# Causal softmax attention: packing the diagonal score blocks of a head group into ten steps instead of twelve

## The edit

The steps of a half become: whole 512-column blocks as before; then one step in which each head's 384-column and 128-column diagonal blocks lie in one bank under one exponential; then one step in which the 256-column blocks of two heads share a bank, so that it has two units, not four. A group has 10 steps and 36 units, where it had 12 steps and 48 exponentials. The 32 `max` items are spread by units over the first 7 steps (26 units), where they were spread over the first 9 (36 units); `row` is in step 7, where it was in step 9. `AFTER` and `BEFORE` are laid out again over the shorter groups: `count` and `slots` move from group 0 into group 1, and the projections `q`, `k`, `v0`, `v1` from the end of group 1 to the start of group 2. Every score, mask and weigh-in matmul is still done, with the same columns.

```diff
+            KH = HALF // P
+            STEPS, HALF_END = [], []
+            for qh in range(NH):
+                d = qh * KH
+                for kt in range(d + 1):
+                    STEPS.append((qh, [[(j, kt, 0)] for j in range(HG)]))
+                STEPS.append((qh, [[(j, d + 1, 0), (j, d + 3, HALF - P)] for j in range(HG)]))
+                STEPS.append((qh, [[(j, d + 2, 0), (j + 1, d + 2, HALF // 2)] for j in range(0, HG, 2)]))
+                HALF_END.append(len(STEPS) - 1)
+            NSTEP = len(STEPS)
+            UNITS = [len(units) for _, units in STEPS]
+            FILL = NSTEP - 3
...
-            AFTER = {(0, 2): ["wvT"], (0, 3): ["wo", "stats"], (0, 4): ["root"], (0, 5): ["norm"], (0, 6): ["xeT"],
-                     (0, 7): ["logits"], (0, 8): ["exp"], (0, 9): ["top"], (0, 10): ["count"], (0, 11): ["slots"],
-                     (1, 0): ["gate", "gate"], (1, 1): ["gate", "gate"], (1, 2): ["gate", "gate"],
-                     (1, 3): ["gate", "gate", "index"]}
-            BEFORE = {(1, 4): ["stats"], (1, 5): ["root"], (1, 6): ["norm"], (1, 7): ["xT"], (1, 8): ["q"], (1, 9): ["k"],
-                      (1, 10): ["v0"], (1, 11): ["v1"]}
+                     (0, 7): ["logits"], (0, 8): ["exp"], (0, 9): ["top"], (1, 0): ["count"], (1, 1): ["slots", "gate"],
+                     (1, 2): ["gate", "gate"], (1, 3): ["gate", "gate"], (1, 4): ["gate", "gate"], (1, 5): ["gate", "index"]}
+            BEFORE = {(1, 6): ["stats"], (1, 7): ["root"], (1, 8): ["norm"], (1, 9): ["xT"], (2, 0): ["q"], (2, 1): ["k"],
+                      (2, 2): ["v0"], (2, 3): ["v1"]}
+            MAX_AT = [MAXES * sum(UNITS[:n]) // sum(UNITS[:FILL]) for n in range(FILL + 1)]
...
+                    def scores(g, n, u):
+                        qh, units = STEPS[n]
                         pe.wait_ge(exp_done, S_.step())
                         ps = psS[:, (S_.pos - 1) % 3, :]
+                        for j, kt, c in units[u]:
+                            hd = g * HG + j
+                            q0 = max(kt * P, qh * HALF)
+                            w = (qh + 1) * HALF - q0
+                            diag = kt * P >= qh * HALF
+                            last = nc.tensor.matmul(ps[:, c:c + w], k_stack[:, hd, kt * P:(kt + 1) * P],
+                                                    q_stack[:, hd, q0:q0 + w], start=True, stop=not diag)
+                            if diag:
+                                last = nc.tensor.matmul(ps[:, c:c + P], identB[:], mask_kq[:], start=False, stop=True)
                         last.then_inc(s_full, 1)
...
-                        pe.wait_ge(exp_done, b * S_PER + (g * len(GROUPS) + n) * HG + HG + 3)
-                        for j in range(HG):
+                        pe.wait_ge(exp_done, b * S_PER + units_to(g, n) + 3)
+                        pieces = [(j, kt, u * HALF + c) for u, unit in enumerate(units) for j, kt, c in unit]
+                        for j, kt, c in sorted(pieces, key=lambda piece: piece[1]):
+                            q0 = max(kt * P, qh * HALF)
+                            w = (qh + 1) * HALF - q0
                             last = nc.tensor.matmul(psO[j * VW:(j + 1) * VW, q0 - qh * HALF:HALF],
-                                                    v_aug[:, kt, g * HG + j, :], probs[:, n % 2, j, 0:w],
-                                                    start=kt == 0, stop=q0 + P == (qh + 1) * HALF)
+                                                    v_aug[:, kt, g * HG + j, :], probs[:, n % 2, c:c + w],
+                                                    start=kt == 0, stop=n in HALF_END)
                         last.then_inc(pv_done, 1)
...
-                                for j in range(HG):
+                                for u in range(UNITS[n]):
                                     act.wait_ge(s_full, S_.step())
-                                    nc.scalar.activation(probs[:, n % 2, j, 0:w], psS[:, (S_.pos - 1) % 3, 0:w], ACT.Exp,
-                                                         scale=SCALE).then_inc(exp_done, 1)
+                                    nc.scalar.activation(probs[:, n % 2, u * HALF:(u + 1) * HALF], psS[:, (S_.pos - 1) % 3, :],
+                                                         ACT.Exp, scale=SCALE).then_inc(exp_done, 1)
```

More of the change, by code:

```diff
@@ L122, in build @@
             v_next = sb("v_next", [P, NT, D])
-            probs = sb("probs", [P, 2, HG, HALF])
+            probs = sb("probs", [P, 2, HG * HALF])
             row_max = sb("row_max", [P, HG * NT])
@@ L154, in build @@
             rw_full, xe_free = sem("rw_full"), sem("xe_free")
-            GROUPS = [(qh, kt) for qh in range(NH) for kt in range((qh + 1) * HALF // P)]
-            FILL = len(GROUPS) - 3
+            KH = HALF // P
[9 more added lines that the diff above has]
+            UNITS = [len(units) for _, units in STEPS]
+            UNITS_PER_G = sum(UNITS)
+            FILL = NSTEP - 3
             MAXES = HG * NT
-            S_PER = NG * len(GROUPS) * HG
+            S_PER = NG * UNITS_PER_G
             D_PER = NG * (MAXES + 1 + NH) + 5 + 5
@@ L162, in build, with units_to @@
             EARLY = HG - 1
+            def units_to(g, n):
+                return g * UNITS_PER_G + sum(UNITS[:n + 1])
             AFTER = {(0, 2): ["wvT"], (0, 3): ["wo", "stats"], (0, 4): ["root"], (0, 5): ["norm"], (0, 6): ["xeT"],
-                     (0, 7): ["logits"], (0, 8): ["exp"], (0, 9): ["top"], (0, 10): ["count"], (0, 11): ["slots"],
-                     (1, 0): ["gate", "gate"], (1, 1): ["gate", "gate"], (1, 2): ["gate", "gate"],
-                     (1, 3): ["gate", "gate", "index"]}
-            BEFORE = {(1, 4): ["stats"], (1, 5): ["root"], (1, 6): ["norm"], (1, 7): ["xT"], (1, 8): ["q"], (1, 9): ["k"],
-                      (1, 10): ["v0"], (1, 11): ["v1"]}
+                     (0, 7): ["logits"], (0, 8): ["exp"], (0, 9): ["top"], (1, 0): ["count"], (1, 1): ["slots", "gate"],
[3 more added lines that the diff above has]
+            MAX_AT = [MAXES * sum(UNITS[:n]) // sum(UNITS[:FILL]) for n in range(FILL + 1)]
             DEPS1 = 77
@@ L177, in d_items @@
                     items.append(("out", b, g - 1, NH - 1) if g > 0 else ("out", b - 1, NG - 1, NH - 1))
-                if n == FILL - 4:
+                if n == HALF_END[0] + 2:
                     items.append(("out", b, g, 0))
@@ L182, in d_items @@
                     if n < FILL:
-                        items += [("max", b2, g2, i) for i in range(MAXES * n // FILL, MAXES * (n + 1) // FILL)]
+                        items += [("max", b2, g2, i) for i in range(MAX_AT[n], MAX_AT[n + 1])]
                     if n == FILL:
@@ L254, in reload @@
                         def reload(g):
-                            sp.wait_ge(s_full, (NG * b + g + 1) * (len(GROUPS) * HG))
+                            sp.wait_ge(s_full, (NG * b + g + 1) * UNITS_PER_G)
                             load_stack(b + 1, g)
@@ L430, in scores @@
                         last.then_inc(s_full, 1)
                     def weigh_group(b, g, n):
[L434 to L437, removed]
+                        qh, units = STEPS[n]
+                        if n in (0, HALF_END[0] + 1):
                             pe.wait_ge(o_free, b * (NG * NH) + NH * g + qh + 1)
-                        pe.wait_ge(exp_done, b * S_PER + (g * len(GROUPS) + n) * HG + HG + 3)
@@ L458, in batch @@
                             pe.wait_ge(max_in, (NG * b + g + 1) * 16)
-                            for n in range(len(GROUPS)):
+                            for n in range(NSTEP):
                                 items = d_items(b, first, last, g, n)
-                                for j in range(EARLY):
-                                    scores(g, n, j)
-                                    for it in items[j:j + 1]:
+                                for u in range(EARLY):
+                                    if u < UNITS[n]:
+                                        scores(g, n, u)
+                                    for it in items[u:u + 1]:
                                         item(*it)
@@ L467, in batch @@
                                 elif g > 0:
-                                    weigh_group(b, g - 1, len(GROUPS) - 1)
+                                    weigh_group(b, g - 1, NSTEP - 1)
                                 elif not first:
-                                    weigh_group(b - 1, NG - 1, len(GROUPS) - 1)
-                                scores(g, n, EARLY)
+                                    weigh_group(b - 1, NG - 1, NSTEP - 1)
+                                for u in range(EARLY, UNITS[n]):
+                                    scores(g, n, u)
                                 for it in items[EARLY:]:
@@ L474, in batch @@
                         if last:
-                            weigh_group(b, NG - 1, len(GROUPS) - 1)
+                            weigh_group(b, NG - 1, NSTEP - 1)
```

(21 more changed lines are left out.)

## What the kernel has to compute

```python
qvk = (h @ Wqvk).reshape(b, s, 3, H, HD)
q, v, k = (qvk[:, :, 0], qvk[:, :, 1], qvk[:, :, 2])
scores = jnp.einsum('bshi,bthi->bsth', q, k)
mask = jnp.where(jnp.arange(s)[None, :] > jnp.arange(s)[:, None], jnp.float32(-jnp.inf), jnp.float32(0.0))
scores = scores + mask[None, :, :, None]
scores = scores / math.sqrt(d)
weights = jax.nn.softmax(scores, axis=2)
wv = jnp.einsum('bsth,bthi->bshi', weights, v).reshape(b, s, d)
return wv @ Wo
```

## The kernel as it stood

| what | value |
|---|---|
| median of 3 runs | 2501.38 us (2491.93 to 2505.28) |
| the profiled execution's own time | 2512.13 us |
| its span in the profile | 2510.2 us |
| granted TensorE clock, mean of the span | 0.817 |
| PE (TensorE) busy | 1862.6 us, 74% |
| DVE (VectorE) busy | 1511.7 us, 60% |
| ACT (ScalarE) busy | 1212.3 us, 48% |
| POOL (GpSimd) busy | 814.1 us, 32% |

### Its profile

The page is one execution under the profiler, slowest core; times in us unless marked ns, Lnnn a source line. Parts: engine busy times, 40 slices in busy tenths (PEclk is TensorE's granted clock), DMA queues, the critical chain, the costliest instruction groups (busy, mean ns, idle before and its releaser), DMA issues. The chain is left out here.

```text
span 2510.2 us, 38128 instructions
## 1 busy us (share of the span) xinstructions
PE 1862.6 (74%) x11633; PEld 1209.7 (48%) x11633; DVE 1511.7 (60%) x2664; ACT 1212.3 (48%) x5446; POOL 814.1 (32%) x654
## 2 busy tenths in 40 slices
PE   1888878976887781066528888888888888788787
PEld 1333333332333231045417676677776677677722
DVE  4766567658757635022257777777777777776422
ACT  0244423542453360010057776767776777677322
POOL 3000006300720451710434444554444554443100
PEclk8688857876898795575569999998889999899977
DMA  3302002200210000024200000000000000000000
GB/s 97 84 22 70 20 1 85 41 21 1 73 39 2 1 1 0 0 74 138 72 9 5 1 1 1 2 1 1 2 2 1 1 1 1 1 2 1 4 16 17
DMA packets 71468, 57.47 MB, mean 23 GB/s; under 512 B 38636, under 2 KB 62895, under 8 KB 68963
## 3 DMA queue, kind: packets, MB, share of 16 engines
q1 hardware_dynamic: 54114, 48.46, 7.4%
q0 software_dynamic: 17152, 6.55, 1.3%
HBM read 52.51 MB, written 31.46 MB: 33 GB/s over the span
## 5 line engine op out<-in xcount | busy, mean ns | idle before, releaser
L509 ACT ACTIVATE probs<-psS 128x512 f32<-128x512 f32 (+3 forms) x768 | 350.8, 491 | 471.6 <-PE psS L429 290.8
L314 POOL DMA_INDIRECT x_slots<-xe,slot_idx x256 | 250.2, 977 | 794.7 <-issue 446.4
L549 DVE TENSOR_REDUCE row_max<-psD 128x1 f32<-128x128 f32 (+7 forms) x512 | 370.8, 754 | 211.9 <-PE psD L349 206.5
L1189 ACT ACTIVATE feat<-feat 128x64 f32<-128x64 f32 x2048 | 489.7, 242 | 13.4 <-DVEq L1294 13.0
L1008 POOL TENSOR_TENSOR feat<-feat,den 128x2048 f32<-128x2048 f32 x64 | 232.0, 3626 | 475.1 <-DVE den L1300 474.4
L1189 ACT ACTIVATION_READ_ACCUMULATOR feat<-feat 128x1 f32 x2048 | 385.2, 188 | 0.0
L348 PE MATMUL psD<-k_stack,q_stack 72*128 72x512 bf16 (+3 forms) x768 | 249.6, 388 | 114.5 <-DVE row_max L549 75.2
L998 POOL DMA_INDIRECT rows<-y_slots,idx x256 | 284.5, 1111 | 99.2 <-issue 71.2
L426 PE MATMUL psS<-q_stack,k_stack 73*128 73x512 bf16 (+3 forms) x768 | 271.1, 378 | 12.2 <-ACT probs L509 6.1
L1089 PE MATMUL psD<-wf,xnT 128*128 128x512 f32 x256 | 167.5, 791 | 103.2 <-DVE atT L1329 102.5
L1137 PE MATMUL psD<-v,atT 128*128 128x128 f32 x1024 | 206.6, 296 | 36.9 <-DVEq L1293 34.1
(11 more groups left out here) (202 smaller groups left out, 3102.6 us busy)
## 6 DMA issues: line engine op xcount, KB each, us to landing
q_stack<-q_parts SPq DMA_DIRECT2D x48, 192.0 KB
k_stack<-k_parts SPq DMA_DIRECT2D x48, 192.0 KB
x_slots<-xe,slot_idx POOLq DMA_INDIRECT x256
rows<-y_slots,idx POOLq DMA_INDIRECT x256, 2.2
q_parts<-parts SPq DMA_DIRECT2D x4, 768.0 KB, 3.5
k_parts<-parts SPq DMA_DIRECT2D x4, 768.0 KB, 3.4
wg<-in_L_ffn_w_gate SPq DMA_DIRECT2D x16, 192.0 KB, 3.5
wu<-in_L_ffn_w_up SPq DMA_DIRECT2D x16, 192.0 KB, 3.9
```

Of the source, the lines that this page charges most:

```text
L314: nc.gpsimd.indirect_dma_start(out=x_slots, out_offset=bass.IndirectOffsetOnAxis(ap=slot_idx[:, t * TOPK + r:t * TOPK + r + 1], axis=0), i ...
L509: nc.scalar.activation(probs[:, n % 2, j, 0:w], psS[:, (S_.pos - 1) % 3, 0:w], ACT.Exp, scale=SCALE).then_inc(exp_done, 1)
L549: d_done(nc.vector.reduce_max(row_max[:, i:i + 1], ps[:, 0:(qt + 1) * P], AX))
L1189: last = nc.scalar.activation(f, f, ACT.Exp, accum_out=den[:, t % 2, s, hg:hg + 1])
```

## Expected

The prediction took TensorE to set the pace of attention. From 2501 us it took 14 us for fewer weigh-ins, added 10 us for denser maxima and took 15 us for moved projections: 2482 us, range 2440 to 2515 us.

## Measured

The edit cost 2.0% of the run time.

The changed kernel takes 2548.18 us (median of 4 runs, 2532.41 to 2560.53) against 2498.42 us for the kernel before beside it: a ratio of 1.0195, with a 95% interval of 1.013 to 1.0261. It is slower, by about 50 us.

A forecast was written before the change was run, and what follows sets the result against it.

The forecast's parts named there:

- The exponentials that go are worth nothing by themselves: In attention, 12 of 48 exponentials in each of 16 head groups lie off TensorE's path; removing them gains nothing by itself.
- Two weigh-ins less a group, -14 us: At the end of head groups, 32 fewer weigh-ins on TensorE's path at 0.45 us each save 14 us.
- fixed share: In each weigh-in of TensorE, about 0.21 us that does not depend on the width in columns.
- Denser maxima, +10 us: VectorE's 32 row maxima a group fall into 26 units, not 36, adding about 10 us to TensorE's waits.
- Moving the projections levels VectorE's load, -15 us: Projections leave crowded group 1 for lighter group 2, gaining about 5 us in each of three sequences, 15 us.
- counter-case: In the first seven steps VectorE limits; TensorE's clock falls, waits grow 48 us, giving 2520 us; slower by over 0.5%: 0.17.

## Afterwards

### Why the prediction was wrong

**The main cause.** The change is slower because it spreads the 32 row maxima of a head group over 7 steps instead of over as large a share of the group as before. With that one number changed (8 steps) the whole changed kernel took 0.998 times the kernel before (0.9941 to 1.0019), not 1.0195; the packing alone, with router and projections left in their old groups, took 0.9908 with 8 steps and 1.0103 with 7; and the kernel before, with nothing packed, took 1.0111 times its own time when its maxima were pressed from 9 steps into 8. In the changed kernel the denser maxima cost 1.0195 - 0.998 = 2.15%, 54 us, give or take 0.8% by the two intervals. They cost it through TensorE's clock: the changed kernel had a granted clock of 0.75 in attention and the one with 8 steps 0.82, with 4170 matmuls in each, 682.6 and 611.4 us busy, and with 169 and 171 us of idle time. One number carries two things in all three pairs: it also moves `row`, which collects the finished maxima, by one step. `row` itself is not seen to cost more, as TensorE waits 16.7 us for the maxima before its transpose with 7 steps and 16.0 us with 8, but no run moved it alone.

Point by point, in the terms of the sum (2501 - 14 + 10 - 15 = 2482 us):

- *The exponentials that go are worth nothing by themselves.* The traces bear it out, though no run took away the exponentials alone: TensorE waited 6.1 us for exponentials before and 4.5 us after, and ScalarE's idle time at them grew from 471.6 to 547.2 us. That TensorE alone sets the pace does not follow: it stood idle for 148.2 of the 799.3 us of attention before, and 135 us of that ended with VectorE.
- *Two weigh-ins less a group, -14 us.* The fixed share was right: the packed weigh-in takes 1.07 us for 0.85 and 0.43 us, 0.21 us less, 6.7 us for 32 of them. With the maxima no denser than before and all side items in their old groups, the packing gained 0.92%, 23 us. That run also holds fewer hand-overs between the engines and a clock of 0.82 for 0.80 in attention, so most of the gain is not this share, and the 0.25 us that the prediction added to each weigh-in for hand-over and lower clock were not measured by themselves.
- *Denser maxima, +10 us.* This is the step that failed: the 32 maxima in fewer steps were to add some waiting for VectorE, 10 us, and they cost 54 us, as lost clock. Pressing the maxima from 8 steps into 7 did not lengthen the waits for them: over all lines they were 120.0 us in attention with 8 steps and 114.6 us with 7, and in the packing alone 77.0 and 80.7 us. (Of these four only the two with the moved router and projections are above the 83.2 us of the kernel before.) A wait was priced at its own length. What these runs show beyond that is the time at half speed behind it, which falls on all matmuls. The 72.4 us that the prediction took for the waits before were also short of the whole: they are one line of the kernel, and with the transposes of the finished maxima TensorE waited 85.9 us.
- *Moving the projections levels VectorE's load, -15 us.* The sign was wrong, and this failed too. Moved alone in the kernel before, together with the layer norm ahead of them, they cost 0.86% (0.34 to 1.37%); in the packed kernel with 8 steps, all moved side items together cost 0.998 - 0.9908 = 0.72%, 18 us. There this is waiting: attention is 9.9 us longer, with 4.8 us less of busy time and 14.7 us more of idle time, and the waits for the maxima grow from 77.0 to 120.0 us while others shrink. At the old place k, v0 and v1 met no maxima; at the start of group 2 they stand in line with them, and in the changed kernel TensorE waits 1.51, 2.41 and 2.77 us there in the third sequence.

The measured terms along this path are 2498 - 23 + 18 + 54 = 2547 us. That this meets the measured 2548 us is no test of them: each term is the difference between two neighbours on a path from the kernel before to the changed one, so they add up by construction. Each ratio is uncertain by about half a per cent, and the path is one of several.

The prediction's own counter-case, that VectorE becomes the limit, TensorE stops oftener and its clock falls, at 2520 us, named the cause; the chance of slower by over 0.5% was put at 0.17. It too went by a wait that the denser maxima lengthen, and by TensorE stopping oftener. With 7 steps for 8 it stopped less often for the maxima, 82 times and not 94 in attention; in the kernel before it was 85 times.

These are the lines of TensorE's timeline in the changed kernel from the start of group 2, the first two behind VectorE's work on q, the third k's own matmul, the last behind VectorE's work on k; the figure in brackets is the idle time before the instruction and who ended it:

```profile
690.32 0.45 PE L362 MATMUL psD<-k_stack,q_stack 72*128 72x512 bf16 x2 [1.51 <-DVEq L621]
693.58 0.82 PE L362 MATMUL psD<-k_stack,q_stack 72*128 72x512 bf16 x2 [2.41 <-DVE wv L574]
...
700.29 3.78 PE L424 MATMUL psD<-xnT,w_dh 128*128 128x512 f32 x4 [0.73 <-DVE row_max L565]
...
710.09 0.61 PE L362 MATMUL psD<-k_stack,q_stack 72*128 72x512 bf16 x1 [2.77 <-DVE row_max L565]
```

In the kernel before, with nothing packed, the denser maxima added 15.9 us of idle time and 12.5 us of busy time to attention, so there they cost by both. What stays open: why the same total of idle time leaves the clock at 0.75 in one kernel and 0.82 in the other. The traces show fewer and somewhat longer waits for the maxima where the clock is lower (in attention 82 of 1.40 us on average with 7 steps and 94 of 1.28 us with 8; in the packing alone 77 of 1.05 us and 84 of 0.92 us), and falls behind them; that the longer waits make the falls is argued from this, as a run that changed the lengths of the waits alone was not made. Nor was it seen where the projections' 0.86% lies when they are moved alone: the profiled execution of that run was as long as that of the kernel before (2510.94 and 2512.13 us), with 10 us more in the groups 1 and 2 of the first three sequences and 15 us less in the rest of attention.

### What to carry to other kernels

When a change makes a stage shorter, look at what else was spread over its steps: side work divided by a smaller number of steps becomes denser, and here one step more or less for it was worth 1 to 2% of the kernel, more than the change itself. Price a wait of TensorE not by its length alone but by the matmuls behind it. Compare two kernels by length times granted clock, and beside it by busy and idle time: where the product is the same, as here (639 us in both, to about 4 us), no cycles were added, and the two times say how much of the loss is slower matmuls (31.5 us here) and how much is waiting (20.9 us). When side work is counted by its waits, add up all lines that wait for it and not the first one alone.

### What the runs showed of the hardware

- TensorE's clock fell to its lower level after waits of 0.70 and 0.50 us close together, of 1.22 us and of 1.64 us, in a stretch in which it was otherwise busy; the same weigh-in then took 1.94 us, not 1.07 us. The Trainium skill, on the page "TensorE: Matmul & The Clock Gate", Part 1, says that the clock is held at half rate by default and that activity releases it. The trace agrees: it shows the two levels, and the lower one behind the stops.
- Two kernels with the same matmuls and the same idle time differed by 71.2 us in TensorE's busy time (682.6 and 611.4 us in attention). So the busy share did not tell how much work there was: 80% in the slow one (682.58 / 851.64) and 78% in the fast one (611.42 / 782.75). The page "Perfetto Trace Analysis" of the Trainium skill, in the section "Identifying the Most-Contended Engine", warns that matmul busy time is no good measure of the distance to the limit, because pipelined instructions look smaller in a trace; in this pair it misleads for another reason, the clock.
- The clock moved with nothing changed in the kernel: among 19 executions of the kernel before on one chip, the shortest took 2480.55 us at a mean clock of 0.834 and the longest 2517.59 us at 0.813.
- Two weigh-ins of four heads, 384 and 128 columns, cost 0.85 and 0.43 us apart and 1.07 us in one go, 0.21 us less.
